# Runs of small matmuls of ones in TensorE's pauses, in a two-layer state-space and expert kernel

## What was changed

A tile of ones of 128 by 128 in f32 is set by GpSimd as its first instruction. A new function issues n matmuls of this tile with itself (128 columns each) into a PSUM bank that holds nothing at that time; nobody reads the result and no semaphore is raised. Calls of 5 to 85 matmuls stand in TensorE's stream at these places: ahead of the first projection, ahead of the projection of u, ahead of the transposes of du, around the transposes and the router of layer 0, ahead of the first experts, behind them, ahead of the transposes of the normalized rows of layer 1, and three times at the start of the second experts. The run of 44 waits for the slots of the tokens first. Everything else is unchanged.

```diff
--- before.py
+++ after.py
@@ -115,6 +115,7 @@
         rstd = sb("rstd", [P, TT])
         expo = sb("expo", [P, TT])
         exp_table = sb("exp_table", [P, 1])
+        ones = sb("ones", [P, P])
         xnT = sb("xnT", [P, KC, TOK])
         gate_th = xnT
         lg = sb("lg", [P, TT, E1])
@@ -233,7 +234,7 @@
                      "lsub0 sel0 slots0 blocks0 route0 conv1_0 conv1_1 u1 w1_0 w1_1 delta1 du1_0 du1_1",
                      "zstat1_0 zh1_0 yz1_0 nstat1_0 zstat1_1 xn1_0 zh1_1 yz1_1 sel1_0 route1_0 wlo1_0",
                      "nstat1_1 sh_h0 xn1_1 sel1_1 route1_1 wlo1_1 out0 sh_h1 out1")
-        POOL = places("zero mw0_1 delta0_1 du0_1 zr0 nr0_0 nr0_1 y1 zr1_0 nr1_0 zr1_1 xlo1_0 nr1_1 xlo1_1")
+        POOL = places("ones zero mw0_1 delta0_1 du0_1 zr0 nr0_0 nr0_1 y1 zr1_0 nr1_0 zr1_1 xlo1_0 nr1_1 xlo1_1")
 
 
 
@@ -377,8 +378,14 @@
                                     ctx_sb[:, h * HALF:(h + 1) * HALF], start=True, stop=True)
                 return ins
 
+            def keep(n, bank):
+                for _ in range(n):
+                    pe.matmul(ps[:, bank, 0:P], ones[:, :], ones[:, :], start=True, stop=True)
+
             def prep0():
 
+                pe.wait_ge(pool_s.sem, POOL["ones"])
+                keep(8, 7)
                 pe.wait_ge(s_in[0], 32)
                 for h in range(2):
                     if h:
@@ -387,6 +394,7 @@
                         mark(pe.matmul(ps[:, 2 * d + h, :], inp[:, 0, d * P:(d + 1) * P],
                                        ctx_sb[:, h * HALF:(h + 1) * HALF], start=True, stop=True), f"xin0_{h}_{d}")
                 pe.wait_ge(s_in[1], 48)
+                keep(18, 7)
                 for h in range(2):
                     pe.wait_ge(dve_s.sem, DVE[f"u0_{h}"])
                     for d in range(ND):
@@ -468,6 +476,7 @@
                 pe.wait_ge(act_s.sem, AC["abs0_0"])
                 pe.wait_ge(dve_s.sem, DVE["max0_0"])
                 y_init(0)
+                keep(50, 7)
                 turn_du(0)
                 for S in range(RING):
                     turn_dbu(S, S)
@@ -688,8 +697,11 @@
             def ffn1():
                 up1(0)
                 shared_up1(0)
+                keep(6, 0)
                 earlier1(0)
+                keep(7, 0)
                 turn_w1(0)
+                keep(5, 0)
                 weight_row(0)
 
                 beside = {4: (shared_down1, 0), 5: (turn_xn, 1, 1), 6: (logits, 1, 1, gate1, E1, 7), 11: (earlier1, 1),
@@ -733,16 +745,22 @@
             pe.sem_inc(b_ready, RING)
             mixer0()
             turn_y(0, 1)
+            keep(18, 0)
             turn_xn(0, 0)
             turn_xn(0, 1)
             pe.wait_ge(s_in[4], 6 * 16)
             logits(0, 0, gate0, E0, 4)
             logits(0, 1, gate0, E0, 5)
+            keep(16, 0)
             earlier0()
             project_in(1, 0)
             mark(project_in(1, 1), "xin1")
+            pe.wait_ge(dve_s.sem, DVE["slots0"])
+            keep(44, 4)
             ffn0()
+            keep(85, 3)
             turn_y(1, 0)
+            keep(20, 3)
             turn_xn(1, 0)
             logits(1, 0, gate1, E1, 6)
             turn_y(1, 1)
@@ -1083,6 +1101,7 @@
 
         @block.gpsimd
         def _(pool):
+            pool.memset(ones[:, :], 1.0).then_inc(pool_s.sem, 1)
             for q in range(RING):
                 for d in range(ND):
                     ins = pool.memset(dA[:, q, d, :].rearrange("p (b l) -> p b l", b=2)[:, :, 0:1], 0.0)
```

## The program it belongs to

```python
x = x + mixer0(ctx, layernorm(x))      # (4, 256, 256), ctx (4, 256, 128)
x = x + experts0(layernorm(x))         # 16 experts, top 4, hidden 448
x = x + mixer1(ctx, layernorm(x))
x = x + experts1(layernorm(x))         # 64 experts, top 6, hidden 32, and a shared expert

# the mixer
x = in_proj_w @ ctx;  u = silu(conv4(x) + conv_b)
dt_lo, B, C = split(x_proj_w @ u)
delta = softplus(dt_proj_w @ dt_lo + dt_proj_b);  A = -exp(A_log)
state = state * exp(delta * A) + (delta * u) * B     # for each of 256 positions
y = (sum_n state * C + D * u) * silu(z)              # z: the normalized x
```

## The kernel as it stood

| | |
|---|---|
| median of 3 runs | 684.11 us (681.16 to 685.58) |
| the profiled execution | 683.73 us, span 681.9 us |
| mean granted clock of TensorE | 0.913 of full speed |
| TensorE matmul busy | 580.2 us (85%) |
| VectorE, ScalarE, GpSimd busy | 464.6, 333.9, 418.9 us |
| chain that ended last | PE 60%, DVE 15%, issue 5%, POOL 5%, ACT 4%, DMA 3% |

### Profiler output for the unedited kernel

How to read it: one execution, slowest core, us unless ns; L and a number is a source line. 1 busy time by engine, 2 the same in 40 slices (tenths; PEclk the granted TensorE clock), 3 DMA queues, 4 the chain that set the end, 5 groups by cost and what they waited for, 6 DMA issues and landing times.

```text
span 681.9 us, 9797 instructions
## 1 busy us (share of the span) xinstructions
PE 580.2 (85%) x2540; PEld 391.9 (57%) x2541; DVE 464.6 (68%) x590; ACT 333.9 (49%) x633; POOL 418.9 (61%) x253
## 2 busy tenths in 40 slices
PE   4949799985389899999999999995167998999996
PEld 1335455544144565666666666663055886888885
DVE  5588998876942578888888887226777758454443
ACT  3477899931134755555555555333022353544442
POOL 0066688860677038888888888671442657666673
PEclk9667999996779999999999999999557998999998
DMA  6206689900134567787766784353200221323220
GB/s 185 65 0 217 216 283 334 356 16 1 70 116 139 147 215 237 228 281 228 251 227 218 220 270 139 116 151 127 77 25 23 71 81 58 94 90 105 74 65 32
DMA packets 58470, 99.70 MB, mean 146 GB/s; under 512 B 7216, under 2 KB 34944, under 8 KB 58440
## 3 DMA queue, kind: packets, MB, share of 16 engines
q1 hardware_dynamic: 31272, 59.91, 27.4%
q10 hardware_dynamic: 23904, 30.81, 14.8%
q0 software_dynamic: 3264, 8.61, 3.9%
HBM read 74.97 MB, written 24.33 MB: 146 GB/s over the span
## 4 chain that ended last, share of the span: by engine, by line
PE 60%; DVE 15%; issue 5%; POOL 5%; ACT 4%; DMA 3%; ACTq 1%; POOLq 0%; DVEq 0%; SPq 0%
PE ps L546 20%; PE ps L580 12%; PE ps L644 11%; PE ps L457 4%; PE ps L571 3%; POOL hC L1101 3%; DVE hs L1320 2%; PE ps L450 2%; PE ps L561 2%; DVE pg L1648 1%; PE ps L519 1%; DVE hx L1651 1%; DVE hT L1658 1%; DMA Csb<-c0d 1%; POOL xd L1135 1%
## 5 line engine op out<-in xcount | busy, mean ns | idle before, releaser
L1101 POOL TENSOR_TENSOR hC<-hs,Csb 128x1024 f32<-128x1024 f32 x64 | 153.5, 2402 | 75.5 <-DVE hs L1320 71.6
L546 PE MATMUL ps<-ug,xdT 128*128 x376 | 160.1, 548 | 3.5 <-issue 1.8
L1320 DVE TENSOR_TENSOR_SCAN hs<-dA,ps 128x1024 f32<-128x1024 f32 x64 | 146.0, 2285 | 14.7 <-PE ps L450 8.2
L546 PEld LDWEIGHTS ps<-ug,xdT 128*128 128x128 f32 x376 | 67.2, 192 | 47.3 <-issue 45.6
L580 PE MATMUL ps<-dn,hT 112*128 x376 | 89.3, 380 | 2.4 <-ACT xdT L918 1.4
L1532 DVE SCALAR_TENSOR_TENSOR pg<-th,ps 128x448 f32<-128x448 f32 x47 | 29.2, 621 | 86.2 <-ACT th L910 85.8
L843 ACT ACTIVATE dA<-delta,negA 128x510 f32<-128x510 f32 x128 | 84.6, 710 | 5.5 <-DVE hs L1320 5.5
L1189 POOL TENSOR_TENSOR h_lo<-hT,h_hi 128x512 fp32r<-128x512 f32 x32 | 41.8, 1307 | 66.9 <-ACT h_hi L1060 66.9
L1154 POOL TENSOR_TENSOR y<-y,hC 128x1024 f32<-128x1024 f32 x32 | 75.4, 2357 | 2.5
L580 PEld LDWEIGHTS ps<-dn,hT 112*128 112x128 f32 x376 | 67.6, 190 | 10.9 <-issue 3.5
L457 PE MATMUL ps<-hC,ident 128*128 128x512 f32 x128 | 63.5, 620 | 5.2 <-POOL hC L1101 5.1
(11 more groups left out here) (206 smaller groups left out, 1015.0 us busy)
## 6 DMA issues: line engine op xcount, KB each, us to landing
ug<-in_up0T SPq DMA_DIRECT2D x16, 896.0 KB, 5.0
g1w<-in_grp SPq DMA_DIRECT2D x32, 384.0 KB, 3.1
Bsb<-bcd ACTq DMA_DIRECT2D x35, 256.0 KB, 4.1
Csb<-bcd ACTq DMA_DIRECT2D x34, 256.0 KB, 3.9
Csb<-c0d SPq DMA_DIRECT2D x32, 256.0 KB, 4.7
dn<-in_down0T SPq DMA_DIRECT2D x16, 448.0 KB, 6.6
xd<-ysb SPq DMA_DIRECT2D x10, 640.0 KB, 5.4
xd_sb<-xd ACTq DMA_DIRECT2D x50, 128.0 KB, 3.6
```

Source lines behind the costliest of these rows:

```text
L546: ins = pe.matmul(ps[:, 2 + part, 0:H0], xdT[:, c % 2, kc, :], ug_flat[:, bass.ds(w * (KC * 2 * H0) + (kc * 2 + part) * H0, H0)], start=(k ...
L1101: return pool.tensor_tensor(hC[:, q, :, :], hs[:, q, :, :], Csb[:, c, :].unsqueeze(1).to_broadcast([P, ND, HALF]), ALU.mult)
L1320: return dve.tensor_tensor_scan(hs[:, q, :, :].rearrange("p a b -> p (a b)"), dA[:, q, :, :].rearrange("p a b -> p (a b)"), driven.rearran ...
```

## Expected

TensorE's own work has to shrink for the time to move, its clock being low after pauses. Gains of 6, 2.5, 4 and 1 us, in all 13 us off 684.1, gave 671.5 us expected, between 664 and 679.

## On the chip

About level: a run takes 0.41% less time than it did.

The changed kernel takes 681.95 us (678.59 to 685.53, 20 runs), the kernel before 684.19 us (681.16 to 690.53, 20 runs). The ratio is 0.9959, with a 95% interval of 0.9942 to 0.9976: faster by 0.4%, where 1.8% was forecast (671.5 against 684.1). The profiled execution of the changed kernel took 680.91 us.

What follows compares the result with a forecast made beforehand.

Steps and rivals of the forecast that it cites:

- this term: Ahead of the transposes of du: 50 filler matmuls last 10.8 us in a 7.61 us pause, about 2 us taken off.
- the preparation and the first mixer steps: Preparation's projections gain 4 to 5 us, first mixer steps 1 to 2; 4 us after about 2 off for the 50.
- Its run of 18: Filler in the preparation: 18 matmuls last 3.9 us, inside a pause of 4.25 us.
- the second projection of u: In the preparation: the first projection goes from 3.75 to 1.9 us and the next two alike.
- The three runs between the first mixer and the first experts: Behind the first mixer 3.46 to 1.9 us, with router and ranks 2.5 us; start of the experts 1 us.
- Behind the first experts: Behind the long pause: transposes, router matmuls, first expert group and the small products around it speed up, sum 6 us.
- The long run of 85: Filler behind the first experts: 18 us in a pause of 21.6 us; 37 us if the clock is not held.
- the router's 16 matmul records: Behind the long pause: 16 router matmuls go from 3.67 to 1.8 us.
- the 12 of the second group of experts: Behind the long pause, called the first expert group in the prediction: 4.12 to 2.8 us.
- The opening of the first experts: Start of the experts: the run of 44 ends some 5 us before it, so only 1 us of gain.
- the price of one filler matmul: Every filler run: 128 columns cost 0.22 us at full clock and twice that at half clock.
- that the tiles of ones raise the clock: Filler on TensorE holds its clock; if not, 85 and 50 run at half speed: 705 us, slower by over 1%: 0.06.

## Looking back

### Why the prediction was wrong

**The main cause: one filler run was longer than the pause it filled.** Fifty matmuls of ones stand ahead of the transposes of du. In the changed kernel VectorE had du ready at 38.98 us, 3.1 us earlier than before, but TensorE was in the filler until 42.45 us, where the kernel before began at 42.17. So the lead of the preparation was gone at once. Without this run the kernel takes 677.01 us, ratio 0.9875 (0.9836 to 0.9914), against 0.9959 (0.9942 to 0.9976) with it: it costs about 5.8 us, 1.9 at least by the ends of the intervals. The traces account for a part of this: without the run the transposes of du start 3.0 us earlier, but the first mixer behind it takes 109.85 us instead of 108.30, so 1.5 us are left at its end.

The prediction put this run down at about 2 us, and this term failed. It had 10.8 us of filler in a pause of 7.61 us, 3.2 us too many, and said itself that the run would eat most of what was won ahead of it; both are more than the 2 us in its sum. It also left out that a run behind a stage at half clock begins at half clock itself: the granted clock was 0.51 from 30 to 32 us, and this run took 11.94 us. And the pause hardly grows when the stage ahead gets faster, as then TensorE is free earlier and so is du: it was 8.1 us (30.88 to 38.98).

**The preparation was sized too high.** The prediction had 5 to 7 us from the preparation and the first mixer steps ahead of the cost of the 50. The preparation's two runs alone gave ratio 0.995 (0.9929 to 0.997), 3.4 us. Its run of 18 was priced at 3.9 us in a pause of 4.25 us. But in the program it stands behind a wait for weights from DRAM that ends at 12.32 us, well into the pause. So it ran from 12.37 to 16.65 us, and u, which the first projection needs, was ready at 14.88. By the changed kernel's chain of waits the projections follow this run directly:

```profile
5.69 6.63 DMA dtp_w<-in_dt_projT
...
12.37 4.29 PE ps L383 x36
16.65 1.73 PE ps L401 x4
```

It outlasts u by 1.5 to 2.6 us in all five traces that have it. The clock also fell again in the second projection of u, which took 3.46 us where 1.9 was forecast. No run moved or shortened this run of 18, so what it costs in time is open.

**The parts by themselves.** The three runs between the first mixer and the first experts alone gave 0.9947 (0.9919 to 0.9975), 3.6 us, where the prediction had 3.5. Those behind the experts alone gave 0.9944 (0.9914 to 0.9974), 3.8 us, where it had 6. Multiplied with the preparation's 0.995 they give 0.984 (10.8 us), inside the interval of the kernel without the 50 (0.9836 to 0.9914). The prediction's terms without the 50 add up to some 15.5 us (its sum of 13.5 was rounded to 13 in the text and to 12.6 in the forecast). So every part pointed the right way and the parts nearly add up, but what they won was about a third less than forecast, and the run of 50 took about half of it. The intervals are wide enough that the 2 us left over (10.8 less 5.8 is 5.0, and 2.8 were measured by the ratio) have no cause of their own here.

**Behind the first experts 6 us were predicted, 3.8 came.** The long run of 85 did not slow anything (it took 19.15 us of a pause of 21.8), the router's 16 matmul records went from 3.67 to 2.00 us, and the 12 of the second group of experts from 4.12 to 2.77. But the router's end now falls into an operation of GpSimd. Timeline of the changed kernel, GpSimd's x_lo and VectorE's first operation after the router, then the same operation once more, 50 us later:

```profile
503.69 2.53 POOL L1195 TENSOR_TENSOR x_lo<-xnT,x_hi 128x1024 fp32r<-128x1024 f32 x1 [4.14 <-ACT x_hi L1053]
...
504.23 2.13 DVE L1626 TENSOR_SCALAR r<-r 128x256 f32<-128x256 f32 x1 [0.23 <-ACT r L1057]
...
554.04 0.29 DVE L1626 TENSOR_SCALAR r<-r 128x256 f32<-128x256 f32 x1
```

and of the kernel before:

```profile
504.42 2.52 POOL L1176 TENSOR_TENSOR x_lo<-xnT,x_hi 128x1024 fp32r<-128x1024 f32 x1 [5.01 <-ACT x_hi L1035]
...
506.63 0.46 DVE L1607 TENSOR_SCALAR r<-r 128x256 f32<-128x256 f32 x1 [1.90 <-ACT r L1039]
```

The addition on r takes 0.29 us where GpSimd is idle. It took 0.46 us in the kernel before, where it began 0.31 us before the end of x_lo (506.94), and 2.13 us in the changed one, where it began 2.0 us before that end (506.22). In both it ended 0.14 or 0.15 us behind x_lo. So 1.67 us of the 1.67 us that the router had won were lost at once. The traces of the six other kernels with filler say the same: with the router at full clock 2.13 to 2.15 us, with it at half clock 0.46 or 0.47. The Trainium skill, SBUF — State Buffer, section "SBUF: two separate sides", says that VectorE in some modes and GpSimd share one port pair, that whoever starts first holds it for the whole instruction and that the other is blocked; these rows agree, with VectorE's operation ending 0.15 us behind GpSimd's. The rows do not show in which mode it ran, and no run moved x_lo alone, so the port as the cause is read from the traces and not isolated. Also, the clock fell within the transposes at 492.18 us, 2.8 us after the run of 85 ended, so these took 1.47 us instead of the 1.0 predicted.

**The opening of the first experts: 1 us was predicted, nothing came.** The run of 44 ends 4.7 us before the experts' first block, and the opening takes 3.35 us at half clock with it and without.

**Right:** the price of one filler matmul (0.22 us at full clock: 170 records of the 85 in 19.15 us), that the tiles of ones raise the clock (0.913 to 0.966), and that each group of runs by itself makes the kernel faster.

**What stays open.** How much the run of 16 costs in the median: by the traces it holds the ranks up by 1.1 to 1.4 us, but cutting it (with the 18 behind the transposes of y) was not told apart in time from leaving it. What the preparation's run of 18 costs. Why taking the 50 out is worth 5.8 us by the times and 1.5 us by the traces at the end of the mixer. And whether the clock, which falls and rises at other places in each execution, is all that spreads the executions of the changed kernel over 6.9 us (678.59 to 685.53): the traces show stretches that differ by it, but there is one trace of each kernel. A single trace can't price a run of 1 to 2 us here: from the transposes of y to the slots the changed kernel's trace takes 23.7 us, and four others with the same runs, or two of them cut, take 20.7 to 21.3.

### What to carry to other kernels

A filler that keeps the clock must end before the data it waits for, in the kernel as it is after the change, and priced at half clock where it may begin so: read the releaser's end in the new trace, and cut the run to it. Look at what the run itself waits for, too: one that stands behind a late wait starts late in its pause. Check each run by itself, since one overlong run ate about half of what all the others won. When TensorE's stage gets shorter, look at what its end now collides with on the other engines.

### What the runs showed of the hardware

**The clock fell while TensorE was busy all the time.** The changed kernel's stretches around the router of layer 0 (32 matmul records of 16 columns, from 159.57 us), columns: length, TensorE busy with records, granted clock, DMA share, GB/s:

```profile
160.00:162.00 2.00, 2.00 (x19) 0.91 0.00 0
162.00:164.00 2.00, 2.00 (x11) 0.50 0.00 0
164.00:166.00 2.00, 2.00 (x11) 0.50 0.00 0
...
168.00:170.00 2.00, 2.00 (x18) 0.88 0.03 8
```

TensorE is busy 2.00 of 2.00 us in each, and the clock goes from full to half (2.4 to 1.2 GHz) within the router's matmuls; it comes back in the last of these rows, some four microseconds into the filler that starts at 164.50 us. With only the runs behind the first experts, the router stays at half clock for its whole 6.85 us. Why it fell is not shown. A profile that shows a busy TensorE does not show that it will keep its clock.

**The same instructions meet the clock in another phase each time.** The router of layer 0 without any filler near it took 3.90, 4.28 and 6.85 us in the traces of three kernels that do the same there, and that reach it within 0.9 us of each other. The Trainium skill, TensorE: Matmul & The Clock Gate, section "What's actually happening", says that the gate's window runs freely and does not start with the kernel, so that the point of transition varies from run to run; these three times fit that, though they are one trace each of three kernels.
